# A graph layer's gather: a fourth tile picked by TensorE in one of four halves instead of a tile fetched row by row

## What was changed

A pair of units now has 13 picked tiles (3, 3, 3 and 4 over its four halves) where it had 12; the row-by-row tile, its index loads, its buffers and the copy are gone. The count of GpSimd's fetches in a pair stays 51 from the second pair on, and in the first pair goes from 52 to 51. The picked tiles still share two PSUM banks, and since a pair has an odd number of them, the banks' order is counted by pairs: the first tile of the first half of each pair waits for the evacuation of the tile just before it, and in that half's first turn the first slot is left empty. All four blocks of the first half (was three) come from raw `x`. The 25 node transposes, which were spread over the first four turns, are done before the first turn, with a different layout of the copy. The first half's attributes are split earlier on VectorE and ScalarE, and SyncE issues their transposes before the second load of `x`.

```diff
-PEG = (3, 3)
+PEG = 3
+PEGS = (3, 4)
-RAW_BLOCKS = 3
+RAW_BLOCKS = HALF
+PAIR_PEG = 2 * PAIR * PEG + 1
+def peg(at, k):
+    return PEGS[1] if at[1] == k == 1 and not (known(at[0]) and at[0] < 0) else PEG
-def peg_slot(k, q, slot):
-    part = peg_slices(k)[q]
-    return part[slot * len(part) // SLOTS:(slot + 1) * len(part) // SLOTS]
+def peg_slot(at, k, q, slot):
+    part, idle = peg_slices(at, k)[q], int(at[1] == k == q == 0)
+    n = SLOTS - idle
+    return part[(slot - idle) * len(part) // n:(slot - idle + 1) * len(part) // n] if slot >= idle else []
+def peg_reuse(at, k, j):
+    return 1 if at[1] == k == j == 0 else BANKS
...
@@ sync
-            sp.dma_start(x_sb[0:112, :], x_rows[0:112, :]).then_inc(row_io, 16)
-            sp.dma_start(x_sb[112:NP, :], x_rows[112:NP, :]).then_inc(row_io, 16)
             transpose(0, 0)
             load_attr(1, 0)
-            for k in range(2):
-                transpose(k, 1 - k)
-                load_half(1, k)
+            transpose(0, 1)
+            load_half(1, 0)
+            sp.dma_start(x_sb[0:112, :], x_rows[0:112, :]).then_inc(row_io, 16)
+            sp.dma_start(x_sb[112:NP, :], x_rows[112:NP, :]).then_inc(row_io, 16)
+            transpose(1, 0)
+            load_half(1, 1)
...
@@ gpsimd
-            gather(0, 0, HTILES, raw=RAW)
-            gather(0, 1, HTILES - PEG[1])
+            gather(0, 0, HTILES, rows=x)
+            pool.wait_ge(h_out, 32 * len(CHUNKS))
+            gather(0, 1, HTILES - PEG)
...
             with pool.Fori(1 + PAIR, UNITS, PAIR) as u:
-                gather(u, 0, HTILES - PEG[0])
-                gather(u, 1, HTILES - PEG[1] - 1)
-                gather(u + 1, 0, HTILES - PEG[0])
-                gather(u + 1, 1, HTILES - PEG[1])
+                gather(u, 0, HTILES - PEG)
+                gather(u, 1, HTILES - PEG)
+                gather(u + 1, 0, HTILES - PEG)
+                gather(u + 1, 1, HTILES - PEGS[1])
...
@@ tensor
-            for i in range(2):
+            for i in range(NODE_TASKS):
                 node_task(i)
...
-            with pe.Fori(1, UNITS) as u:
-                for s in range(UNIT):
-                    turn(u, s)
+            def pair(n):
+                for a in range(PAIR):
+                    for s in range(UNIT):
+                        turn(unit_of((n, a)), s, at=(n, a))
+
+            pair(0)
+            with pe.Fori(1, UNITS // PAIR) as n:
+                pair(n)
...
@@ vector
+                if q and four:
+                    for j in peg_ends(at, k, q - 1):
+                        evacuate(u, at, k, j)
```

More of the change, by code:

```diff
@@ L23 @@
 SLOTS = 2 * BLOCK
-UPEG = sum(PEG)
-PMAX = max(PEG)
 WIN = 32
@@ L45 @@
 KP = P
-assert AGGW >= N + WIN and KS <= P and 0 < REST <= HALF and TILES - UNITS * UNIT * BLOCK <= HTILES - PMAX
-PICKS = PMAX * TILE
+assert AGGW >= N + WIN and KS <= P and 0 < REST <= HALF and TILES - UNITS * UNIT * BLOCK <= HTILES - max(PEGS)
 PICK_ROW = TILE + 2
@@ L51 @@
 PAIR = 2
[L52 to L62, removed]
@@ L65, in peg_slices, with known, place, before @@
-def peg_slices(k):
-    work = [(j, c) for j in range(PEG[k]) for c in range(NC)]
+GROUPS = UNITS // PAIR
+assert UNITS % PAIR == 1 and PEGS == (PEG, BLOCK)
+PAIR_PEG = 2 * PAIR * PEG + 1
+def known(i):
+    return isinstance(i, int)
+def place(u):
+    return (u - 1) // PAIR, (u - 1) % PAIR
+def before(at):
+    return (at[0], at[1] - 1) if at[1] else (at[0] - 1, PAIR - 1)
+def behind(at):
+    return (at[0], at[1] + 1) if at[1] < PAIR - 1 else (at[0] + 1, 0)
+def peg(at, k):
+    return PEGS[1] if at[1] == k == 1 and not (known(at[0]) and at[0] < 0) else PEG
@@ L68, in peg_slices, with peg_before, peg_after @@
+def peg_before(at, k):
+    n, a = at
+    return 0 if known(n) and n < 0 else PAIR_PEG * n + PEG * (1 + 2 * a + k)
+def peg_after(at, k):
+    n, a = at
+    return 0 if known(n) and n < 0 and (n, a, k) != (-1, 1, 1) else peg_before(at, k) + peg(at, k)
+def peg_slices(at, k):
+    work = [(j, c) for j in range(peg(at, k)) for c in range(NC)]
     return [work[q * len(work) // HALF:(q + 1) * len(work) // HALF] for q in range(HALF)]
-def peg_slot(k, q, slot):
-    part = peg_slices(k)[q]
-    return part[slot * len(part) // SLOTS:(slot + 1) * len(part) // SLOTS]
+def peg_slot(at, k, q, slot):
+    part, idle = peg_slices(at, k)[q], int(at[1] == k == q == 0)
+    n = SLOTS - idle
+    return part[(slot - idle) * len(part) // n:(slot - idle + 1) * len(part) // n] if slot >= idle else []
@@ L77, in picks_before, with peg_ends @@
 def picks_before(h, q):
     return HALF * (h - 1) + 1 + q
[L82 to L98, removed]
+def peg_ends(at, k, q):
+    return [j for j, c in peg_slices(at, k)[q] if c == NC - 1]
@@ L99, in gnn_layer, with peg_bank @@
+def peg_bank(at, k, j):
+    n, a = at
+    first = 1 if known(n) and n < 0 else 0
+    return (PEG * (2 * a + k) + first + j) % BANKS
+def peg_reuse(at, k, j):
+    return 1 if at[1] == k == j == 0 else BANKS
+def gnn_layer(nc, x, src, src_rows, dst, attr, attr_rows, w1, w1_part, b1, w2, ws, wn, out):
     fp32, bf16, fp16, i32 = (mybir.dt.float32, mybir.dt.bfloat16, mybir.dt.float16, mybir.dt.int32)
@@ L169, in gnn_layer @@
         idx_sb = [sb(f"idx{k}", [P, HTILES], i32) for k in range(2)]
-        srcb = [sb(f"srcb{k}", [NP, PICKS], i32) for k in range(2)]
-        srcx = [sb(f"srcx{k}", [NP, PICKS], fp16) for k in range(2)]
-        pick = [sb(f"pick{k}", [NP, NC, PMAX, PICK_ROW], bf16) for k in range(2)]
+        srcb = [sb(f"srcb{k}", [NP, PEGS[k] * TILE], i32) for k in range(2)]
+        srcx = [sb(f"srcx{k}", [NP, PEGS[k] * TILE], fp16) for k in range(2)]
+        pick = [sb(f"pick{k}", [NP, NC, PEGS[k], PICK_ROW], bf16) for k in range(2)]
         nat = [sb(f"nat{k}", [P, HTILES, ED]) for k in range(2)]
@@ L248, in landed @@
             k, q = s // HALF, s % HALF
-            each = max(0, min(BLOCK, HTILES - PEG[k] - q * BLOCK))
+            each = max(0, min(BLOCK, HTILES - PEG - q * BLOCK))
             first = BLOCK if k == 0 else each
+            if s == UNIT - 1:
+                return 16 * first + 16 * each * min(u, 1)
             if known(u) and u == UNITS:
@@ L261, in last_slot @@
             v, a = at
[L262 to L285, removed]
+            if a == 0:
+                eng.wait_ge(gathered[UNIT - 1], 16 * v + 32)
         def next_block(u, s):
@@ L292, in flag_on @@
             return eng.value_load(misfits[0:1, 0:1], min_val=0, max_val=TPAD * TILE)
-        assert max(c for k in range(2) for j, c in peg_slices(k)[0]) < NC * (HALF - 1) // HALF
+        assert max(c for at in ((0, 0), (0, 1)) for k in range(2) for j, c in peg_slices(at, k)[0] if peg(at, k) == PEG
+                   ) < NC * (HALF - 1) // HALF
         NODE_TASKS = -(-NC // 4)
-        assert 2 < NODE_TASKS <= 2 * HALF
+        NODE_EARLY = 5
+        assert 2 < NODE_EARLY < NODE_TASKS <= NODE_EARLY + 2
         ps_count = ps_l2[0][0:1, (BLOCK + 1) * D:(BLOCK + 1) * D + 1]
@@ L323, in load_attr, with load_half @@
                 sp.dma_start(nat[k][:, :, :], attr[h]).then_inc(nat_in[k], 16)
-            def load_half(u, k, at=None, parts=(None, None), first=None):
+            def load_half(u, k, at=None):
                 h = 2 * u + k
@@ L380, in _ @@
                 sp.dma_start(h_v[112:NP, c0:c1], h_sb[112:NP, c0:c1]).then_inc(h_out, 16)
+            transpose(0, 0)
+            load_attr(1, 0)
+            transpose(0, 1)
+            load_half(1, 0)
             sp.dma_start(x_sb[0:112, :], x_rows[0:112, :]).then_inc(row_io, 16)
             sp.dma_start(x_sb[112:NP, :], x_rows[112:NP, :]).then_inc(row_io, 16)
-            transpose(0, 0)
-            load_attr(1, 0)
-            for k in range(2):
-                transpose(k, 1 - k)
-                load_half(1, k)
+            transpose(1, 0)
+            load_half(1, 1)
             def pair(v):
@@ L391, in pair @@
                 transpose(u, 1)
[L392 to L398, removed]
+                load_half(u + 1, 0, (v, 0))
                 transpose(u + 1, 0)
-                load_half(u + 1, 1, (v, 0), slots[1:3])
+                load_half(u + 1, 1, (v, 0))
                 transpose(u + 1, 1)
-                load_half(u + 2, 0, (v, 1), slots[3:5])
+                load_half(u + 2, 0, (v, 1))
                 transpose(u + 2, 0)
-                load_half(u + 2, 1, (v, 1), slots[5:7])
+                load_half(u + 2, 1, (v, 1))
             pair(0)
-            with sp.Fori(1, ROW_GROUPS) as v:
+            with sp.Fori(1, GROUPS) as v:
                 pair(v)
-            pair(ROW_GROUPS)
             sp.wait_ge(nat_in[0], 16 * (UNITS + 2))
@@ L440, in _, with gather @@
             pool.iota(lim_i[:, :], [[NP, LIMS], [0, UNIT]], base=-NP, channel_multiplier=0).then_inc(iota_set, 1)
-            def gather(u, k, tiles, raw=0):
+            def gather(u, k, tiles, rows=h_dram):
                 pool.wait_ge(idx_in[k], 16 * u + 16)
@@ L446, in gather @@
                 for j in range(tiles):
```

(136 more changed lines are left out.)

72 lines of the change are left out of this document (17 added, 55 removed).

## The computation

```python
h = relu(layernorm(x))                       # [3125, 96]
w = relu(edge_attr @ W1.T + b1) @ W2.T + b2  # [103125, 96]
msg = w * h[src]
agg = segment_sum(msg, dst, 3125)
out = x + relu(h @ Ws.T + bs + agg @ Wn.T + bn)
```

## Where the time went without the edit

| what | value |
|---|---|
| time, median of 3 runs | 836.23 us (834.1 to 837.03) |
| the profiled execution: its own time, its span | 837.05 us, 835.2 us |
| PE (TensorE matmul) busy | 783.3 us, 94% |
| PEld (weight load) busy | 712.1 us, 85% |
| DVE (VectorE) busy | 648.8 us, 78% |
| POOL (GpSimd) busy | 619.8 us, 74% |
| ACT (ScalarE) busy | 235.4 us, 28% |
| picking matmuls (L714) | 3675 |
| indirect fetches (L450) from `h`, from `x` | 636, 12 |
| single-row fetches, SyncE's queue, ScalarE's queue | 880, 528 |
| chain that ended last, by engine | POOL 27%, PE 26%, SPq 19%, issue 17%, DMA 9%, DVE 2% |

### Profiler output for the unedited kernel

The page is one execution under the profiler, slowest core; times in us unless marked ns, Lnnn a source line. Parts: engine busy times, 40 slices in busy tenths (PEclk is TensorE's granted clock), DMA queues, the critical chain, the costliest instruction groups (busy, mean ns, idle before and its releaser), DMA issues.

```text
span 835.2 us, 27595 instructions
## 1 busy us (share of the span) xinstructions
PE 783.3 (94%) x7240; PEld 712.1 (85%) x7240; DVE 648.8 (78%) x2306; ACT 235.4 (28%) x372; POOL 619.8 (74%) x657
## 2 busy tenths in 40 slices
PE   1499999999999899999999999899999999899997
PEld 0499999998998898998998888799898898898996
DVE  8679878778778687787787777678777778787884
ACT  8722223222223122222223222222122222222221
POOL 6767777777777777777777777777777777777774
PEclk9999999999999999999999999999999999999997
DMA  7835444545544644544644544464454454454451
GB/s 203 153 76 110 99 84 99 112 85 97 113 84 85 122 85 88 111 95 88 119 88 88 105 101 88 88 117 89 84 114 97 83 114 96 83 103 106 91 116 31
DMA packets 161241, 83.37 MB, mean 100 GB/s; under 512 B 136750, under 2 KB 149920, under 8 KB 161166
## 3 DMA queue, kind: packets, MB, share of 16 engines
q1 hardware_dynamic: 136228, 49.46, 28.2%
q0 software_dynamic: 20736, 31.89, 20.2%
q10 hardware_dynamic: 4202, 1.36, 0.7%
HBM read 52.97 MB, written 2.40 MB: 66 GB/s over the span
## 4 chain that ended last, share of the span: by engine, by line
POOL 27%; PE 26%; SPq 19%; issue 17%; DMA 9%; DVE 2%; DVEq 0%; POOLq 0%
POOL gathered L450 27%; PE ps_g L714 15%; SPq L285 10%; PE ps_l L685 6%; DMA stackT<-stack 5%; PE ps_ag L697 3%; DMA gathered<-h_rows,idx 3%; SPq L278 3%; SPq L365 3%; PE ps_l L669 2%; SPq L343 1%; SPq L331 1%; SPq L382 1%; DVE stats L811 0%; SPq L323 0%
## 5 line engine op out<-in xcount | busy, mean ns | idle before, releaser
L450 POOL DMA_INDIRECT gathered<-h_rows,idx x636 | 606.0, 953 | 201.0 <-issue 187.3
L714 PE MATMUL ps_g<-h_part,pick 125*128 125x288 bf16 x3675 | 673.8, 286 | 0.0
L714 PEld LDWEIGHTS ps_g<-h_part,pick 125*128 125x128 bf16 x3675 | 359.0, 116 | 14.8
L879 DVE TENSOR_SCALAR pick<-srcx 125x384 bf16<-125x384 f16 x1250 | 344.2, 343 | 6.0 <-issue 3.9
L685 PE MATMUL ps_l<-w_sb,relu 97*128 97x96 f32 x1616 | 292.3, 264 | 0.0
L685 PEld LDWEIGHTS ps_l<-w_sb,relu 97*128 97x128 f32 x1616 | 266.5, 193 | 21.6
L697 PEld LDWEIGHTS ps_ag<-hot,msg 128*96 128x96 f32 x1616 | 230.5, 165 | 23.3 <-DVE msg L904 1.9
L697 PE MATMUL ps_ag<-hot,msg 128*96 128x32 f32 x1616 | 225.3, 222 | 1.7 <-DVE msg L904 1.7
L526 ACT ACTIVATE relu<-ps_l 96x512 f32<-96x512 f32 x202 | 119.7, 593 | 370.9 <-PE ps_l L669 210.5
L904 DVE TENSOR_TENSOR msg<-ps_l,gathered 128x384 f32<-128x384 f32 x202 | 112.1, 555 | 101.7 <-PE ps_l L685 81.4
L669 PE MATMUL ps_l<-stackT,w_s 122*96 122x512 bf16 x202 | 79.3, 392 | 30.5 <-DMA stackT<-stack 30.3
(11 more groups left out here) (83 smaller groups left out, 123.4 us busy)
## 6 DMA issues: line engine op xcount, KB each, us to landing
row_sb<-h_rows SPq DMA_DIRECT2D x880, 0.4 KB
gathered<-h_rows,idx POOLq DMA_INDIRECT x636
srcb<-src_rows SPq DMA_DIRECT2D x51, 187.5 KB
row_sb<-h_rows ACTq DMA_DIRECT2D x528, 0.4 KB
nat<-attr_half SPq DMA_DIRECT2D x53, 136.0 KB
out_rows<-fin_sb ACTq DMA_DIRECT2D x24, 46.9 KB
x_sb<-x_in SPq DMA_DIRECT2D x1, 1050.0 KB
idx<-src_half SPq DMA_DIRECT2D x52, 8.0 KB
```

The costliest lines, as they stand in the source:

```text
L450: pool.indirect_dma_start(g_sb[k][:, j, :], None, x[:, :] if j < raw else h_dram[:, :], bass.IndirectOffsetOnAxis(ap=idx_sb[k][:, j:j + 1] ...
L714: last = mm(ps[:, 0:NPARTS * D], pick[k][:, c, at, 0:TILE], h_part[:, c].rearrange("p n f -> p (n f)"), start=(c == 0), stop=(c == NC - 1))
L879: last = v.tensor_scalar(pick[k][:, c, PMAX - PEG[k]:PMAX, 0:TILE], srcx[k][:, cols].rearrange("p (j e) -> p j e", e=TILE), float(c), None ...
```

## A guess before measuring

The prediction took TensorE alone as the new bound, at 65.1 us a pair against GpSimd's 63.75. Its sum was 836.2 + 16 (added matmuls) + 4 (waits, wider picks) - 5 (start) = 851 us, range 841 to 862.

## Measured

Change in run time: +7.0%.

The changed kernel takes 893.71 us (median of 4 runs, 890.65 to 895.45); the kernel before, on the same chip, takes 835.28 us. The ratio is 1.0696, with a 95% interval of 1.0667 to 1.0724. The profiled execution took 893.63 us, with a span of 891.5 us.

The account below looks back on a forecast made before the run.

Parts of the forecast that it names:

- GpSimd's fetches and TensorE pace the middle almost equally, with 1.7 us of slack a pair: Middle of the kernel before: GpSimd's 51 fetches take 63.75 us a pair, TensorE is busy 62.1 us of it.
- 25 more picking matmuls cost 3.0 us a pair, and a pair then needs 65.1 us: TensorE in each of 12 pairs: 0.12 us per added matmul, 62.1 + 3.0 = 65.1 us against GpSimd's 63.75.
- After the slack, 16 us are left of the added work: TensorE over 12 pairs: of 36 us added, the slack takes in about 20, leaving 16.
- The wait for a bank behind the four-tile half, wider picks and leftover waits add some 4 us: Bank wait, wider picks on VectorE and leftover waits for transposed attributes: together some 4 us added.
- About 5 us gained at the start: Start: first transpose issued before the second load of x, node transposes out of the first turns; about 5 us less.
- GpSimd's earlier and fewer fetches are of no use once TensorE is the bound: GpSimd's four earlier fetches and one fewer in the first pair, about 6 us, count for nothing in the sum.
- The strongest way to the other side: Added matmuls hide under GpSimd's pace and its 6 us gain counts in full: 830 us; faster by over 0.3%, chance 0.06.

## Looking back

### Why the prediction was wrong

The main cause of the measured 58.4 us is one hand-over of a PSUM bank per pair of units, placed at the end of VectorE's loop. With thirteen picked tiles on two banks, the first tile of a pair has to wait until VectorE has evacuated the last tile of the pair before. The evacuation stands as the first instruction of VectorE's next loop round, and VectorE idles 1.8 us at the loop's end. TensorE therefore stood idle for 2.7 to 3.0 us ten times, and around the end of each of these waits the granted clock fell to 0.50, for 3.4 us seven times and for 6.8 us three times. Moving the evacuation ahead of the loop's end, with nothing else changed, brought the time from 893.7 to 848.8 us: 45.0 of the 58.4 us. What remains is 13 us over the kernel before. The pairs and the rest of layer 1 are some 22 us longer there than before, by TensorE's 300 more matmuls and the short waits that stay, and the two ends are 9 us shorter.

Point by point:

- *GpSimd's fetches and TensorE pace the middle almost equally, with 1.7 us of slack a pair.* Right; the slack was nearer 2 us (pairs of 63.4 us, of which TensorE needs 61.4). Left without the fourth tile, the kernel takes 832.1 us, about GpSimd's pace again, while with it the chain that ended last is 89% TensorE.
- *25 more picking matmuls cost 3.0 us a pair, and a pair then needs 65.1 us.* The 3.0 is right: the four turns of the four-tile half are longer by 0.73 us each than plain ones (4.54 against 3.81), which is six matmuls of 0.12. Once the long wait was away, every pair took 65.02 us, and TensorE was busy 198.74 of 200 us. That this meets 65.1 so well is partly luck. Without the fourth tile TensorE's own pair took 61.4 us, not the 62.1 that the sum started from; and 0.6 of the 65.02 us is the border turn, with the short wait and the slot left empty.
- *After the slack, 16 us are left of the added work.* Right in size: with the evacuation moved, twelve pairs at 65.02 instead of 63.4 make 19.
- *The wait for a bank behind the four-tile half, wider picks and leftover waits add some 4 us.* This is the step that failed. The bank wait was named, but priced as a short wait: 0.8 to 0.9 us each is in fact what it cost at the two borders that are no loop's end, and in the kernel with the repeated bank moved to the middle of the pair (12 waits, 10.8 us in all, 854.4 us). Two things were left out. First, ten of the twelve hand-overs lie across the end of VectorE's loop. That gap was there in the kernel before too, as idle time of VectorE in front of an evacuation with nothing to wait for (11.7 us in six places between 200 and 600 us); it was harmless since the next bank was free. Second, TensorE's idling costs again through the clock. With each gap filled by 22 useless matmuls, the wait's end as late as before, the kernel took 875.1 us, 18.6 less: the clock's share, less some 2 us for the one short wait that was overfilled. The waits were 29.2 us and the clock's loss about 21, where the prediction had 4 for everything.
- *About 5 us gained at the start.* Right in size: the tenth turn's layer 1 came 4.3 us earlier, and picking began 5.8 us earlier. It began at half speed in both kernels, until about 45 us in the changed one and until 47.6 us in the one before.
- *GpSimd's earlier and fewer fetches are of no use once TensorE is the bound.* Right in the middle; at the end of the program GpSimd was done early, and that gave 5.0 us which the sum didn't have.

The strongest way to the other side, that the matmuls hide under GpSimd's pace, didn't happen: no pair of the changed kernel was faster than 65.4 us. The forecast of 851 us is close to the 848.8 and 854.4 us of the two kernels without the long wait.

On the clock, the Trainium skill's page "TensorE: Matmul & The Clock Gate" (Part 1) says that a gate between the clock source and the array halves the clock when the engine has been idle. The trace agrees: the granted clock was 1.00 ahead of each long wait and fell to 0.50 within 0.9 us of its end, and it stayed at 1.00 there once the same gaps were filled. On the gap at the loop's end, the Trainium skill's page "Runtime: NRT & Kernel Launch" (Instruction fetch mechanics) says that a taken branch to code outside the small window of fetched instructions stalls the engine until that code has come. The trace here has the gap at each of the ten ends of VectorE's loop, 1.8 to 2.2 us long in the changed kernel, and not at the border that is written out. That fetching code fills it is not shown: one packet of 8 KB of the queue that the profile calls instruction starts within 0.3 us of the beginning of each of the ten gaps and takes 0.3 to 0.5 us, and the profile doesn't say for which engine.

### What to carry to other kernels

When a change makes the number of items per loop round odd against two buffers, one hand-over per round becomes direct; look where it falls. An engine's loop end is a hidden gap of its own, so put whatever another engine waits for in front of it, or place the direct hand-over in the middle of the body. For TensorE, price a wait with the half clock that may follow: here 2.7 us of idling cost about 2 us more, and a single 0.9 us of idling cost nothing more; a filled gap is cheaper than an empty one. When the bound moves from one engine to another, waits that were harmless on the old path have to be priced anew.

### What the runs showed of the hardware that wasn't expected

- At the end of a loop whose body is 16 turns, VectorE idles with nothing to wait for: 1.8 to 2.2 us in the changed kernel, and between 1.4 and 2.4 us in the kernel before and the variants. A hand-over at the same point of straight code has no such gap.
- The granted clock fell from 1.00 to 0.50 around the end of each single idle span of 2.7 to 3.0 us, and once in the kernel before behind one of 2.44 us, but not behind that kernel's other spans in the middle (0.45 to 2.15 us), nor behind the single ones of 0.4 to 0.9 us in the variants. In the kernel without the fourth tile it fell twice behind two spans of 0.7 to 1.1 us close together. It came back after 3.4 us or 6.8 us, and behind the wait TensorE was busy all that time. At the start of the changed kernel it stayed at 0.50 from 28 to 44 us, though TensorE was busy 2.00 of 2 us in the windows from 38 us on.
- The column of the granted clock read 1.00 in the kernel before until 47.6 us, while its matmuls took 0.64 and 0.69 us as at the half clock, where the same ones take 0.38 and 0.41 us at full clock.
- 242 matmuls that nothing reads (22 at each of 11 borders) made a kernel 18.6 us faster.
